# Embedding bags and two MLPs on one core: six chunks a slot, the first MLP by blocks, and the second by features

## The chip, the cores and the metric

The kernel runs on one core of a Trainium2 chip. The time is what the device takes for one execution, in microseconds; the profiled execution also has a span, from its first instruction to its last.

## The reference

There are 26 tables of 12,500 rows of 64 floats, a batch of 512, and 50 indices for each table and batch element.

```python
def _mlp(x, w1, b1, w2, b2):
    h = jax.nn.relu(x @ w1.T + b1)
    return jax.nn.relu(h @ w2.T + b2)
dense_x = _mlp(dense_features, d_w1, d_b1, d_w2, d_b2)      # 512 -> 512 -> 64
pooled = jax.vmap(lambda tbl, idx: jnp.take(tbl, idx, axis=0).sum(axis=1))(emb_tables, sparse_features)
features = jnp.concatenate([dense_x, transposed pooled], axis=1)
logits = _mlp(features, o_w1, o_b1, o_w2, o_b2)             # 1728 -> 512 -> 1
```

## The kernel before

Four tables (G) are read by GpSimd with indirect DMAs, 800 in 40 steps of 20. VectorE adds the steps (`add_gathered`, at the slots of the list `SUM_SLOT`). The other 22 (T) are summed by matmuls. An index is split into a high part (one of 128) and a low part (one of ROWS = 98). For each **pair** of batch elements VectorE compares both parts with a ramp, which gives one-hot matrices (`onehots`, L310, two instructions for a chunk of pairs); TensorE multiplies them into a 128 x 98 count matrix in PSUM (`count_group`, L459, a **group** of 5 pairs fills one of NCNT = 3 PSUM buffers), and ScalarE copies a group to SBUF (`copy_counts`, L407). TensorE then multiplies the counts with the table (`accumulate`, L478): 98 table rows, three bfloat16 parts each, so 294 matmuls for a **slot** of 128 batch elements. VectorE makes the three parts of the table piece by piece (`split_piece`, L325 and L327, seven pieces a table).

A table has four slots, 22 tables have 88. The 64 pairs of a slot are 13 groups in NC = 7 **chunks** (six of 10 pairs, one of 4). TensorE's order in a slot is: count chunk c of the next slot, accumulate piece c of this one (**burst** c), for c = 0 to 6. VectorE's order is written out in `table(t)`: at step p of slot k it builds the chunk that lies AHEAD = 3 chunks past the next slot's chunk p, and after it, by the dictionary `SPLIT_AT`, a split of a table piece, and by other constants a join of two half sums (L356), an index split, or an add of gathered rows. Slot 0 carries three splits, slots 1 and 2 one each, slot 3 two. There are NBUF = 4 one-hot buffers, so one-hots number n wait until TensorE has counted chunk n-4. All engines run their lists strictly in order.

The first MLP (L496) runs ahead of table 0, its products among the counts of the first groups. Loads are issued by the SP queue; the table loads wait for counts of TensorE's progress (`PACE`). Finished pooled sums of table pairs are spilled to memory, and loaded back (`BACK`) over a count buffer when the last slot starts; then the second MLP runs (L496 again, 13 feature blocks of 128 and the dense block).

## Time and profile before

| what | us |
|---|---|
| median of 3 runs | 1303.5 (1302.12 to 1303.95) |
| the profiled execution's own time | 1302.02 |
| its span | 1299.9 |
| first accumulating matmul | 35.5 |
| last accumulating matmul ends | 1241.4 |

The loop over the tables fills the time between the last two lines; ahead of it lie the first MLP and the first splits, behind it the second MLP. An engine's busy time is read against the stretch that it is taken from.

### The profile page before, as it was taken

The page shows a single profiled execution, that of the slowest core. Times are in us where ns is not written, and L with a number is a line of the kernel's source. Part 1 is how long each engine was busy: PE and PEld are TensorE (multiplying, and loading weights), DVE is VectorE, ACT ScalarE, POOL GpSimd, SP SyncE. Part 2 cuts the span into 40 slices and gives each one's busy share as a digit, 9 for nine tenths or more (in the row PEclk, how much of TensorE's full clock was granted, in tenths as well). Part 3 has the DMA queues.
Part 4 walks back from the last instruction along what each step waited for, and adds up shares of the span by engine and source line. Part 5 has one row for each costly group of instructions (what it writes and reads, how often), then busy time and mean ns, then how long its engine had stood idle before and what let it go on. Part 6 is the DMA issues. An engine that isn't in the chain of part 4 may idle for free.

```text
span 1299.9 us, 80337 instructions
## 1 busy us (share of the span) xinstructions
PE 1221.3 (94%) x37304; PEld 1055.7 (81%) x37304; DVE 1184.8 (91%) x1674; ACT 1065.6 (82%) x1177; POOL 950.5 (73%) x817
## 2 busy tenths in 40 slices
PE   7899999999999999999899999999999999999998
PEld 3788888888888888888788888888888898888843
DVE  5999999999999999999999999999999999999600
ACT  4788898988889888898888989889889898988601
POOL 7876778788777777887776777788777877788200
PEclk9999999999999999999999999999999999999999
DMA  7232433323234242433424333243342433323410
GB/s 210 52 108 56 109 76 93 101 76 101 74 104 108 62 110 54 113 95 75 108 53 112 88 80 97 75 109 83 85 109 60 110 77 92 102 76 83 160 39 1
DMA packets 83207, 116.14 MB, mean 89 GB/s; under 512 B 22527, under 2 KB 53459, under 8 KB 82876
## 3 DMA queue, kind: packets, MB, share of 16 engines
q1 hardware_dynamic: 57276, 84.74, 21.9%
q0 software_dynamic: 25600, 26.27, 10.4%
q8 instruction: 296, 4.85, 1.6%
q14 instruction: 35, 0.29, 0.1%
HBM read 108.30 MB, written 2.62 MB: 85 GB/s over the span
## 4 chain that ended last, share of the span: by engine, by line
PE 58%; DVE 33%; issue 8%; DMA 1%; ACT 1%; SPq 0%; DVEq 0%
PE ps_pooled L478 37%; DVE onehots L310 20%; PE ps_counts L459 16%; DVE table_rest L325 7%; PE ps_counts L496 4%; DVE table_last_part L327 2%; DVE gathered_added L342 2%; PE ps_pooled L496 2%; DVE pooled_stage L356 1%; DMA counts<-d_w1T 1%; ACT counts L407 0%; DVE gathered_pooled L347 0%; DVE lo_twice L295 0%; DVE hi_twice L292 0%; DVE quotient L289 0%
## 5 line engine op out<-in xcount | busy, mean ns | idle before, releaser
L407 ACT ACTIVATE counts<-ps_counts 128x980 bf16<-128x980 f32 (+1 forms) x1144 | 1044.9, 982 | 154.9 <-PE ps_counts L459 138.2
L279 POOL DMA_INDIRECT gathered_rows<-tables,gather_row x800 | 945.0, 1181 | 261.0 <-issue 242.7
L478 PE MATMUL ps_pooled<-counts,table_rest 128*64 128x128 bf16 x8624 | 843.1, 222 | 6.0 <-issue 5.7
L478 PE MATMUL ps_pooled<-counts,table_raw 128*64 128x128 bf16 x8624 | 822.4, 222 | 18.5 <-DVE table_last_part L327 14.0
L478 PE MATMUL ps_pooled<-counts,table_last_part 128*64 128x128 bf16 x8624 | 807.2, 220 | 5.5 <-issue 5.0
L478 PEld LDWEIGHTS ps_pooled<-counts,table_raw 128*64 128x64 bf16 x8624 | 716.7, 110 | 72.8 <-DVE table_last_part L327 17.0
L478 PEld LDWEIGHTS ps_pooled<-counts,table_rest 128*64 128x64 bf16 x8624 | 737.1, 110 | 8.5 <-issue 7.9
L478 PEld LDWEIGHTS ps_pooled<-counts,table_last_part 128*64 128x64 bf16 x8624 | 733.3, 111 | 6.9 <-issue 6.4
L310 DVE TENSOR_TENSOR onehots<-hi_twice,ramp 128x1280 bf16<-128x1280 bf16 (+1 forms) x616 | 468.5, 761 | 29.3 <-PE ps_counts L459 28.7
L459 PE MATMUL ps_counts<-onehots 50*128 50x98 bf16 x11264 | 367.5, 205 | 43.8 <-DVE onehots L310 36.0
L310 DVE TENSOR_TENSOR onehots<-lo_twice,ramp 128x980 bf16<-128x980 bf16 (+1 forms) x616 | 380.2, 617 | 0.0
L459 PEld LDWEIGHTS ps_counts<-onehots 50*128 50x128 bf16 x11264 | 272.6, 95 | 109.8 <-DVE onehots L310 43.7
L327 DVE TENSOR_TENSOR table_last_part<-table_rest 128x896 bf16<-128x896 f32 (+3 forms) x154 | 168.1, 1092 | 5.3
L325 DVE TENSOR_TENSOR table_rest<-table_raw 128x896 f32<-128x896 f32 (+3 forms) x154 | 166.7, 1082 | 0.0
L342 DVE TENSOR_TENSOR gathered_added<-gathered_added,gathered_rows 128x1280 f32<-128x1280 f32 x32 | 47.5, 1485 | 0.0
L411 ACT ACTIVATE counts<-ps_counts,bias_o 128x512 f32<-128x512 f32 x4 | 2.7, 687 | 49.1 <-PE ps_counts L496 49.1
L396 DVE COPY counts<-ps_counts 128x512 f32<-128x512 f32 x2 | 1.3, 686 | 38.4 <-PE ps_counts L491 38.4
L356 DVE TENSOR_TENSOR pooled_stage<-ps_pooled,half_sum 64x512 f32<-64x512 f32 x22 | 15.1, 688 | 20.2 <-ACT half_sum L418 19.6
L418 ACT ACTIVATE half_sum<-ps_pooled 64x512 f32<-64x512 f32 x22 | 13.0, 592 | 15.5 <-PE ps_pooled L478 15.0
L496 PE MATMUL ps_counts<-counts,gathered_rows 128*128 128x512 f32 x48 | 21.9, 592 | 0.0
L496 PE MATMUL ps_counts<-counts,table_raw 128*128 128x512 f32 x48 | 21.7, 601 | 0.0
L496 PEld LDWEIGHTS ps_counts<-counts,table_raw 128*128 128x128 f32 x48 | 8.8, 190 | 12.6 <-issue 12.6
(31 smaller groups left out, 115.8 us busy)
## 6 DMA issues: line engine op xcount, KB each, us to landing
table_raw<-tables SPq DMA_DIRECT2D x220, 224.0 KB
gathered_rows<-tables,gather_row POOLq DMA_INDIRECT x800
table_raw<-tables SPq DMA_DIRECT2D x44, 192.0 KB
table_raw<-tables SPq DMA_DIRECT2D x44, 168.0 KB
index<-bag_index SPq DMA_DIRECT2D x22, 128.0 KB
table_raw<-tables SPq DMA_DIRECT2D x88, 30.0 KB
pooled_spill<-pooled_stage SPq DMA_DIRECT2D x10, 256.0 KB
counts<-pooled_spill SPq DMA_DIRECT2D x1, 2560.0 KB, 13.4
```

The costliest lines, as they stand in the source:

```text
L279: nc.gpsimd.indirect_dma_start(g_buf[n % NGB][:, s, j, :], None, tables.rearrange("t v e -> (t v) e"), bass.IndirectOffsetOnAxis(g_row[:, ...
L310: last = nc.vector.tensor_tensor(dst[:, 0:m, :].rearrange("p m (w two) -> p m w two", two=2), src[:, col:col + m, :].unsqueeze(2).broadcas ...
L325: nc.vector.tensor_tensor(left, whole, first, ALU.subtract).then_inc(rest_ready, 1)
L327: nc.vector.tensor_tensor(last, left, second, ALU.subtract).then_inc(table_split, 1)
L342: nc.vector.tensor_tensor(g_acc[:, :, :, :], before[:, :, :, :], g_buf[n % NGB][:, :, :, :], ALU.add).then_inc(g_added, 1)
L356: nc.vector.tensor_tensor(stage[h, :], ps_acc[i][h, :], half_sum[h, :], ALU.add).then_inc(joined, 1)
L407: nc.scalar.activation(out, src, ACT.Copy).then_inc(counts_ready, 1)
L411: nc.scalar.activation(dst, ps, ACT.Relu, bias=bias).then_inc(mlp_used, 1)
L418: nc.scalar.activation(half_sum[i * HALF:(i + 1) * HALF, :], ps_acc[i][(1 - i) * HALF:(2 - i) * HALF, :], ACT.Copy).then_inc(half_ready, 1)
L459: last = nc.tensor.matmul(ps_cnt[x % NCNT][:, h, q * ROWS:(q + 1) * ROWS], oh_hi[ch % NBUF][j, o, :], oh_lo[ch % NBUF][j, o, :], start=Tru ...
L478: last = nc.tensor.matmul(ps_acc[t % 2][h:h + HALF, k * SLOT:(k + 1) * SLOT], part[x][:, w:w + E], cnt[:, l, :], start=(n < 2), stop=(n >= ...
L496: last = nc.tensor.matmul(ps, lhs, rhs, start=(start and k == 0), stop=(stop and k == len(pairs) - 1))
```

## The change

One-hots, counts and bursts go in six chunks a slot (five of 10 pairs, the last of 14, three groups); bursts end at rows 15, 30, 45, 60, 75 and 98, no longer at the seven pieces, which stay for loads and splits (their count is now NP). The first layer's inputs come in four blocks, each multiplied as it lands, and the gather indices come between them. In the second MLP the loop over features is the outer one, its loads are cut and spread, the transposes of the gathered tables move ahead of the last spilled feature, and the last layer's products lie among those of the layer before it.

```diff
-    CHUNK = 2 * GROUP
-    CHUNKS = [(q, min(CHUNK, PAIRS - q)) for q in range(0, PAIRS, CHUNK)]
+    CUTS = [*range(0, NG - 2, 2), NG]
+    CHUNKS = [(GROUPS[a][0], sum(m for _, m in GROUPS[a:b])) for a, b in zip(CUTS, CUTS[1:])]
+    BURST = [g * ROWS // NG for g in CUTS]
-    SPLIT_AT = {(1, 1): 0, (2, 2): 1, (3, 4): 2, (3, 5): 3, (0, 0): 4, (0, 1): 5, (0, 3): 6}
+    SPLIT_AT = {(1, 1): 0, (2, 1): 1, (3, 3): 2, (3, 5): 3, (0, 0): 4, (0, 1): 5, (0, 3): 6}
-    INDEX_AT = (1, 5)
+    INDEX_AT = (1, 4)
-    SUM_SLOT = [n * 11 // 5 + 2 for n in range(NSUM)]
+    SUM_SLOT = [n * 23 // 10 + 2 for n in range(NSUM)]
...
-            sp.wait_ge(g_added, adds_until(NSUM - 1))
-            sp.dma_start(w_b, o_w1T[E + KA * P:, :].rearrange("(k p) n -> p k n", p=P)).then_inc(weights_loaded, 16)
             sp.wait_ge(slot_done, (T - 1) * NSLOT)
-            sp.dma_start(w_a, o_w1T[E:E + KA * P, :].rearrange("(k p) n -> p k n", p=P)).then_inc(weights_loaded, 16)
+            for k in range(KA):
+                sp.wait_ge(group_ready, (T - 1) * GT + NG + (k + 1) * NG // 3)
+                sp.dma_start(w_a[:, k, :], o_w1T[E + k * P:E + (k + 1) * P, :]).then_inc(weights_loaded, 16)
             sp.wait_ge(slot_done, T * NSLOT - 1)
             sp.wait_ge(spilled, LATE * 16)
-            sp.dma_start(BACK, spill.rearrange("u p n -> p u n")).then_inc(back_loaded, 16)
+            for i in range(LATE // 2):
+                if i >= 2:
+                    wait_used(sp, (T - 1) * NP + 2 * i - 4)
+                sp.dma_start(BACK[:, 2 * i:2 * i + 2, :], spill[2 * i:2 * i + 2, :, :].rearrange("u p n -> p u n")
+                             ).then_inc(back_loaded[i], 16)
+            sp.wait_ge(g_added, adds_until(NSUM - 1))
+            sp.dma_start(w_b, o_w1T[E + KA * P:, :].rearrange("(k p) n -> p k n", p=P)).then_inc(weights_b_loaded, 16)
...
+            for n in range(NBUF):
+                onehots(0, n)
             dve.wait_ge(g_idx_loaded, 16)
...
-            for n in range(NC + AHEAD):
+            for n in range(NBUF, NC + AHEAD):
                 onehots(0, n)
...
+                for l in range(BURST[b], BURST[b + 1]):
+                    c = sum(l >= x for x in PIECE[1:])
+                    part = parts_of(t * NP + c)
+                    if k == 0 and l in (PIECE[c], BURST[b]):
+                        pe.wait_ge(table_split, t * NP + c + 1)
...
-                product(ps_acc[m % 2][:, :], [(w_d1[:, k, m * P:(m + 1) * P], xT[:, k, :]) for k in range(KD)])
+                for k in range(KD):
+                    if m == 0:
+                        pe.wait_ge(layer1_loaded[k], 2 * 16)
+                    product(ps_acc[m % 2][:, :], [(w_d1[:, k, m * P:(m + 1) * P], xT[:, k, :])],
+                            start=(k == 0), stop=(k == KD - 1))
+                    if m == 0 and k < 2:
+                        for n in range(2 * k, 2 * k + 2):
+                            count_group(0, n)
...
+            out_layer1(-1, start=True)
+            for k in range(LATE):
+                if k % 2 == 0:
+                    pe.wait_ge(back_loaded[k // 2], 16)
+                if k == KA:
+                    pe.wait_ge(weights_b_loaded, 16)
+                if k == LATE - 1:
+                    for x in range(NGF):
+                        transpose_gathered(x)
+                out_layer1(k)
             pe.wait_ge(joined, T)
             pe.wait_ge(feat_used, NGF)
             for m in range(KH):
                 c = slice(m * P, (m + 1) * P)
                 product(ps_cnt[m // 2][:, m % 2, :], [(w_feat[k][:, c], feat[k]) for k in range(LATE, KF)], start=False)
+                if m >= 1:
+                    pe.wait_ge(mlp_used, KH + 1 + m)
+                    out_layer2(m - 1)
             pe.wait_ge(mlp_used, 2 * KH + 1)
-            product(ps_acc[0][0:1, :], [(w_o2[:, k:k + 1], h_o[:, k, :]) for k in range(KH)])
+            out_layer2(KH - 1)
```

Three places show how the order moves. The first is VectorE in slot 0 of table 1, from step p = 2 to step p = 3, before:

```order
L310 TENSOR_TENSOR onehots<-hi_twice,ramp 128x1280 [waits group_ready]
L310 TENSOR_TENSOR onehots<-lo_twice,ramp 128x980
L356 TENSOR_TENSOR pooled_stage<-ps_pooled,half_sum 64x512 [waits half_ready]
L310 TENSOR_TENSOR onehots<-hi_twice,ramp 128x512 [waits group_ready]
L310 TENSOR_TENSOR onehots<-lo_twice,ramp 128x392
L325 TENSOR_TENSOR table_rest<-table_raw 128x768 [waits table_piece_used,table_loaded3]
L327 TENSOR_TENSOR table_last_part<-table_rest 128x768 [waits table_rest_ready]
L342 TENSOR_TENSOR gathered_added<-gathered_rows 128x1280 [waits gathered0,gathered1]
```

and now:

```order
L327 TENSOR_TENSOR onehots<-hi_twice,ramp 128x1792 [waits group_ready]
L327 TENSOR_TENSOR onehots<-lo_twice,ramp 128x1372
L373 TENSOR_TENSOR pooled_stage<-ps_pooled,half_sum 64x512 [waits half_ready]
L327 TENSOR_TENSOR onehots<-hi_twice,ramp 128x1280 [waits group_ready]
L327 TENSOR_TENSOR onehots<-lo_twice,ramp 128x980
L342 TENSOR_TENSOR table_rest<-table_raw 128x768 [waits table_piece_used,table_loaded3]
L344 TENSOR_TENSOR table_last_part<-table_rest 128x768 [waits table_rest_ready]
L359 TENSOR_TENSOR gathered_added<-gathered_rows 128x1280 [waits gathered0,gathered1]
```

The one-hots of 14 pairs (1792 and 1372 elements) come where those of 10 came, and 10 pairs stand where 4 stood, so that the last split of the table (768 elements) has ten more pairs of one-hots ahead of it.

The second is TensorE at the start of the program, before:

```order
L459 MATMUL ps_counts<-onehots 128x98 [waits onehot_ready]
L459 MATMUL ps_counts<-onehots 128x98 x9
L459 MATMUL ps_counts<-onehots 128x98 [waits onehot_ready]
L459 MATMUL ps_counts<-onehots 128x98 x9
L459 MATMUL ps_counts<-onehots 128x98 [waits onehot_ready]
L459 MATMUL ps_counts<-onehots 128x98 x9
L459 MATMUL ps_counts<-onehots 128x98 [waits counts_ready,onehot_ready]
L459 MATMUL ps_counts<-onehots 128x98 x9
L496 MATMUL ps_pooled<-counts 128x512 [waits layer1_loaded]
L496 MATMUL ps_pooled<-counts 128x512 x3
L459 MATMUL ps_counts<-onehots 128x98 [waits counts_ready,onehot_ready]
L459 MATMUL ps_counts<-onehots 128x98 x9
```

and now (L478 is the counting matmul, L516 the product):

```order
L516 MATMUL ps_pooled<-counts 128x512 [waits layer1_loaded0]
L478 MATMUL ps_counts<-onehots 128x98 [waits onehot_ready]
L478 MATMUL ps_counts<-onehots 128x98 x9
L478 MATMUL ps_counts<-onehots 128x98 [waits onehot_ready]
L478 MATMUL ps_counts<-onehots 128x98 x9
L516 MATMUL ps_pooled<-counts 128x512 [waits layer1_loaded1]
L478 MATMUL ps_counts<-onehots 128x98 [waits onehot_ready]
L478 MATMUL ps_counts<-onehots 128x98 x9
L478 MATMUL ps_counts<-onehots 128x98 [waits counts_ready,onehot_ready]
L478 MATMUL ps_counts<-onehots 128x98 x9
L516 MATMUL ps_pooled<-counts 128x512 [waits layer1_loaded2]
L516 MATMUL ps_pooled<-counts 128x512 [waits layer1_loaded3]
```

Three of the four products of the first output block no longer stand behind the last load; two stand ahead of groups that were counted first.

The third is the SP queue's end, before:

```order
L247 DMA gathered_rows<-o_w1T 128x7x512 [waits gathered_rows_added]
L249 DMA table_raw<-o_w1T 128x6x512 [waits slot_done]
L252 DMA counts<-pooled_spill 128x10x512 [waits spilled,slot_done]
L254 DMA logits<-half_sum 1x512 [waits mlp_used]
```

and now:

```order
L260 DMA table_raw<-o_w1T 128x512 [waits group_ready,slot_done]
L260 DMA table_raw<-o_w1T 128x512 [waits group_ready] x5
L266 DMA counts<-pooled_spill 128x2x512 [waits spilled,slot_done]
L266 DMA counts<-pooled_spill 128x2x512
L266 DMA counts<-pooled_spill 128x2x512 [waits table_piece_used] x3
L269 DMA gathered_rows<-o_w1T 128x7x512 [waits gathered_rows_added]
L271 DMA logits<-half_sum 1x512 [waits mlp_used]
```

The weights for the first six features have moved ahead of the gathered tables' last add, in six loads; the sums come back in five loads instead of one, and the other weights come last.

## Rows read from the trace of the kernel before

**Rows 1.** The page: busy time (share) per engine, the chain's shares, the copies of counts.

```profile
PE 1221.3 (94%) x37304; PEld 1055.7 (81%) x37304; DVE 1184.8 (91%) x1674; ACT 1065.6 (82%) x1177; POOL 950.5 (73%) x817
...
PE 58%; DVE 33%; issue 8%; DMA 1%; ACT 1%; SPq 0%; DVEq 0%
...
L407 ACT ACTIVATE counts<-ps_counts 128x980 bf16<-128x980 f32 (+1 forms) x1144 | 1044.9, 982 | 154.9 <-PE ps_counts L459 138.2
```

**Rows 2.** Windows: stretch, then busy us of PE, PEld, DVE, ACT, POOL; granted clock; DMA.

```profile
60.00:1200.00 1140.00, 1084.67 (x35152) 970.06 (x35147) 1115.04 (x1579) 1001.73 (x1105) 892.91 (x758) 0.99 0.34 89
...
1227.00:1232.00 5.00, 2.40 (x46) 2.40 (x47) 0.00 (x0) 0.00 (x0) 0.00 (x0) 0.70 1.05 391
```

**Rows 3.** Waits between 60 and 1214 us: total us, times, longest us.

```profile
PE ps_counts L459 <- DVE onehots L310: 24.0, 23, 1.7
...
DVE onehots L310 <- PE ps_counts L459: 17.2, 25, 1.6
...
PE ps_counts L459 <- ACT counts L407: 0.2, 1, 0.2
```

**Rows 4.** Timeline of VectorE in table 7: start us, duration us, instruction.

```profile
440.33 0.82 DVE L310 TENSOR_TENSOR onehots<-hi_twice,ramp 128x1280 bf16<-128x1280 bf16 x1
441.07 0.66 DVE L310 TENSOR_TENSOR onehots<-lo_twice,ramp 128x980 bf16<-128x980 bf16 x1
441.65 0.42 DVE L310 TENSOR_TENSOR onehots<-hi_twice,ramp 128x512 bf16<-128x512 bf16 x1
441.98 0.35 DVE L310 TENSOR_TENSOR onehots<-lo_twice,ramp 128x392 bf16<-128x392 bf16 x1
442.26 0.82 DVE L310 TENSOR_TENSOR onehots<-hi_twice,ramp 128x1280 bf16<-128x1280 bf16 x1
...
454.42 1.48 DVE L342 TENSOR_TENSOR gathered_added<-gathered_added,gathered_rows 128x1280 f32<-128x1280 f32 x1
455.82 0.82 DVE L310 TENSOR_TENSOR onehots<-hi_twice,ramp 128x1280 bf16<-128x1280 bf16 x1
```

**Rows 5.** Chain that ended last, around table 21's slot 1: start us, us, what.

```profile
1199.53 1.32 DVE onehots L310 x2
...
1200.90 0.62 PE ps_counts L459 x20
...
1208.80 1.46 PE ps_pooled L478 x48
...
1212.28 0.29 PE ps_counts L459 x8
1212.57 1.13 PE ps_pooled L478 x36
1213.70 0.56 PE ps_counts L459 x20
```

**Rows 6.** The same chain ahead of table 0.

```profile
2.16 8.88 DMA counts<-d_w1T
...
11.09 5.07 PE ps_pooled L496 x8
...
25.09 3.63 PE ps_pooled L496 x8
...
29.32 1.41 DVE onehots L310 x2
```

**Rows 7.** The same chain, from the last slot on.

```profile
1226.99 2.61 issue
1229.60 5.10 PE ps_pooled L478 x128
...
1241.43 39.33 PE ps_counts L496 x88
1280.77 0.45 PE ps_counts L491 x4
...
1282.67 10.55 PE ps_counts L496 x24
```

More of the change, by code:

```diff
@@ L50, in embedding_bag_mlp_program @@
     PIECE = [0, 14, 28, 41, LAST, 70, 86, ROWS]
-    PARTS = [[(0, P)] if PIECE[c + 1] <= LAST else [(0, P - 16), (P - 16, P - 1)] for c in range(NC)]
+    PARTS = [[(0, P)] if PIECE[c + 1] <= LAST else [(0, P - 16), (P - 16, P - 1)] for c in range(len(PIECE) - 1)]
+    NP = len(PARTS)
     WIDE = max(b - a for a, b in zip(PIECE, PIECE[1:])) * E
@@ L170, in embedding_bag_mlp_program @@
         spilled = sem("spilled")
-        back_loaded = sem("sums_loaded_back")
-        layer1_loaded = sem("layer1_loaded")
+        back_loaded = [sem(f"sums_loaded_back{i}") for i in range(LATE // 2)]
+        layer1_loaded = [sem(f"layer1_loaded{k}") for k in range(KD)]
         dense_loaded = sem("dense_loaded")
         weights_loaded = sem("weights_loaded")
+        weights_b_loaded = sem("weights_b_loaded")
         mlp_ready = sem("mlp_ready")
@@ L181, in groups_before @@
         def groups_before(s, c):
-            return s * NG + min(2 * c, NG)
+            return s * NG + CUTS[c]
         def loads_until(n):
-            return sum(2 * 16 * len(PARTS[x % NC]) for x in range(n % RAW, n + 1, RAW))
+            return sum(2 * 16 * len(PARTS[x % NP]) for x in range(n % RAW, n + 1, RAW))
         def adds_until(n):
@@ L230, in _ @@
                     sp.dma_start(dst, src).then_inc(dense_loaded, 16)
-            for c in range(NC):
+            for c in range(NP):
                 if c == TAIL:
@@ L448, in count_group @@
                 q0, m = GROUPS[g]
[L449 removed]
+                c = CHUNK_OF[g]
                 ch = k * NC + c
@@ L472, in accumulate @@
                     pe.wait_ge(counts_ready, t * GT + (k + 1) * NG)
-                for l in range(PIECE[c], PIECE[c + 1]):
+                for l in range(BURST[b], BURST[b + 1]):
[3 more added lines that the diff above has]
+                        pe.wait_ge(table_split, t * NP + c + 1)
                     for x in range(3):
@@ L480, in accumulate @@
                                                 start=(n < 2), stop=(n >= 3 * ROWS - 2))
-                if c == NC - 1:
-                    last.then_inc(slot_done, 1)
-                elif k == NSLOT - 1:
-                    last.then_inc(piece_used, 1)
+                    if l == ROWS - 1:
+                        last.then_inc(slot_done, 1)
+                    elif k == NSLOT - 1 and l == PIECE[c + 1] - 1:
+                        last.then_inc(piece_used, 1)
             def transpose_gathered(x):
@@ L498, in product @@
                     last.then_inc(mlp_ready, 1)
-            for n in range(4):
-                count_group(0, n)
-            pe.wait_ge(layer1_loaded, 2 * 16)
             for m in range(KH):
@@ L505, in _ @@
                     pe.wait_ge(mlp_used, m - 1)
-                product(ps_acc[m % 2][:, :], [(w_d1[:, k, m * P:(m + 1) * P], xT[:, k, :]) for k in range(KD)])
+                for k in range(KD):
+                    if m == 0:
[5 more added lines that the diff above has]
+                            count_group(0, n)
                 for n in range(4 + 2 * m, 6 + 2 * m):
@@ L517, in _ @@
                     for c in range(NC):
-                        for g in range(2 * c, min(2 * c + 2, NG)):
+                        for g in range(CUTS[c], CUTS[c + 1]):
                             n = (k + 1) * NG + g
@@ L524, in _, with out_layer1, out_layer2 @@
                         accumulate(t, k, c)
-            pe.wait_ge(weights_loaded, 3 * 16)
-            pe.wait_ge(back_loaded, 16)
-            pe.wait_ge(counts_ready, T * GT)
-            for m in range(KH):
-                c = slice(m * P, (m + 1) * P)
-                product(ps_cnt[m // 2][:, m % 2, :],
-                        [(w_dense[:, c], dense_x[:, :])] + [(w_feat[k][:, c], feat[k]) for k in range(LATE)], stop=False)
-            for x in range(NGF):
-                transpose_gathered(x)
+            def out_layer1(k, start=False, stop=False):
+                lhs, rhs = (w_feat[k], feat[k]) if k >= 0 else (w_dense, dense_x[:, :])
+                for m in range(KH):
+                    product(ps_cnt[m // 2][:, m % 2, :], [(lhs[:, m * P:(m + 1) * P], rhs)], start=start, stop=stop)
+            def out_layer2(m):
+                product(ps_acc[0][0:1, :], [(w_o2[:, m:m + 1], h_o[:, m, :])], start=(m == 0), stop=(m == KH - 1))
+            pe.wait_ge(weights_loaded, (KA + 1) * 16)
+            pe.wait_ge(counts_ready, T * GT)
+            out_layer1(-1, start=True)
[8 more added lines that the diff above has]
+                out_layer1(k)
             pe.wait_ge(joined, T)
```

57 lines of the change are left out of this document (29 added, 28 removed).

## The prediction

> **What bounds the kernel now.** I began with the page: TensorE is busy 94% of the span, VectorE 91%, and the chain that ended last runs over TensorE for 58% and VectorE for 33% [rows 1]. That names two engines and settles nothing, so I took the stretch of the tables alone, 60 to 1200 us. There VectorE is busy 1115 of 1140 us, 98%, TensorE 1085 [rows 2]. The waits of that stretch fit: VectorE waits for TensorE's counts 17.2 us in all, for a free one-hot buffer, and TensorE waits 24.0 us for one-hots alone [rows 3]. So VectorE is the bound of the loop, and its only real idle time is those 17.2 us. TensorE gets ahead nowhere for long: it stands in slot 0, which carries three splits and a join for VectorE, and runs at its own pace in the other three.
>
> TensorE's pace comes from the chain behind the last such stall: from 1200.90 to 1213.70, 12.8 us for a slot [rows 5], of which 0.07 is the restart (0.62 for the first 20 counting matmuls, 0.56 for the later ones). Four slots are 50.9 us. A table takes (1226.8 - 35.5) / 22 = 54.2 us, and the difference is what VectorE costs. Hence the way to count: find when VectorE passes the last split of the last table (at 1199.53, where the chain goes on with one-hots [rows 5]), then add two slots of TensorE, the last slot, and the second MLP. I shift each of these.
>
> **Ahead of table 0: -8.0.** The chain goes from the last load of the first MLP (2.16 + 8.88, landed at 11.04) over products to 29.32, where VectorE may build the last one-hots before the splits; it then works without a stop [rows 6]. Now only one block of four stands behind the last landing. The bytes are the same, so I let it land at 11.04 again; 3.63 us for four blocks [rows 6] is 0.91 for one, so the first output is done near 12.0, say 12.3, where it was 16.16: -3.8. Besides, the last one-hots before the splits are now number 8, which wants groups 8 and 9, counted behind the third output block, where number 9 wanted groups 10 and 11, behind the fourth: one block less, 3.63 + 0.56 = 4.2. Together -8.0. VectorE next asks for group 12, behind four splits; TensorE reaches it behind one more output block and the second layer. The two come out close, so this cover is thin, and a microsecond or two hangs on it. Bounds: -4.2 if eight loads land so much later that the first part is lost, -8.3 if the block's product follows the landing at once.
>
> **One-hots: -11.8.** From start to start the instructions of 10 pairs take 0.74 and 0.58, those of 4 pairs 0.33 and 0.28 [rows 4]. By the durations, 768 elements more cost 0.82 - 0.42 = 0.40, so 0.52 ns each; 1280 elements are 0.67, and 0.07 is left as the fixed part from start to start. Merging 4 into 14 keeps the elements and drops two fixed parts, 0.14 a slot; 84 slots lie ahead of that last split. No row shows an instruction of 1792 elements; the two sizes that are shown lie on one line with 0.07, and if the fixed part were what the duration holds, 0.82 - 0.67 = 0.15, the term would be -25. Below, it can be nothing only if the larger form ran slower per element, which nothing shows. The Trainium skill, "VectorE: DVE Perf Modes", section on the TRN2 errata, gives an instruction from SBUF 58 cycles plus its elements over the mode's rate, and says beside it that a single operation measures about 150 fixed cycles. By 58 cycles (60 ns at the page's 0.96 GHz) this term would be an estimated -10, by 150 (156 ns) -26. The trace's starts side with the first, its durations with the second, and starts are what add up on a full engine.
>
> **VectorE's waits: -13.2.** One-hots n wait for chunk n-4. That limit is three bursts of TensorE, about 3 x 1.82 = 5.5 us before and 3 x 2.08 = 6.2 now. It was met in slot 3, just behind the quick chunk of 4 pairs. Per slot TensorE gains more than VectorE: a burst of 48 matmuls takes 1.46 and one of 36 1.13, so 27.5 ns each and 0.14 fixed, and 20 and 8 counting matmuls 0.56 and 0.29, so 0.09 fixed [rows 5]; one burst less saves 0.23 against VectorE's 0.14. VectorE therefore arrives in slot 3 some 0.3 us less ahead, and the limit is 0.7 further off: about 1.0 us of room, against waits that are 0.7 us in the mean and 1.6 at most [rows 3]. I leave 4 of the 17.2 us; the bounds are 0 and all of it.
>
> **Adds: -2.8.** With steps of 2.3 slots, 36 steps fall before slot 84, not 38; an add takes 1.40 from start to start [rows 4]. The three late ones run in the last slot, where VectorE has nothing else.
>
> **The split's place: +0.8.** Ten more pairs stand ahead of the table's last split: 0.61 becomes 1.79 between them, +1.18. Behind it, TensorE waited 1.37 for the next slot's one-hots [rows 5]; these are now built, and 12 table rows are left, 36 x 0.0275 = 1.0: -0.4.
>
> **TensorE's own saving: -0.5.** 0.23 x 88 = 20 us of TensorE are off the path: at 50.0 us a table it has more than 3 us to spare. If VectorE had that much room too, all of it would count. Only two slots lie behind the last stall.
>
> **The last slot: -3.5.** At 1226.99 TensorE is 7 matmuls into it; it ends at 1241.43 [rows 7]. 294 matmuls at 27.5 ns are 8.1 us, and it took 14.6: 6.5 us are lost in an "issue" gap of 2.61, in 128 matmuls that take 5.10 where 3.52 were due, and in what follows. From 1227 to 1232 the DMA engines are full (1.05): three large loads are under way together. The granted clock is 0.70 there [rows 2], so part of the stretch was at the lower level, 1.2 GHz, behind the 2.61 us in which TensorE stood. TensorE waits for nothing that the profile shows, so I take it that its instructions come late over the same engines. Now 1.5 MB of weights are in before, but the sums (2.5 MB) still come within the slot, and 1.8 MB behind them. I give back about half; bounds 0 and -6.5.
>
> **The second MLP: -1.45.** From 1281.22 to 1282.67 TensorE stands behind VectorE's copies of the transposes [rows 7]; they now lie behind four products of 39.33 / 44 = 0.89. Taking the features outermost changes no count of products; the early products of the last layer fill no gap, since TensorE has none there but the one before the last of them, which stays: 0. The sums and weights of later features have many times 3.6 us; without that cover each load would cost its landing.
>
> **Sum.** 8.0 + 11.8 + 13.2 + 2.8 - 0.8 + 0.5 + 3.5 + 1.45 = 40.5. The profiled execution took 1302.0, so 1261.5; the median was 1.5 above it, so 1263.
>
> **The rivals.**
> A, as above: 1263, 1255 to 1271. Chance 0.60.
> B, VectorE's waits stay: buffers come back in chunks, and the 14-pair chunk comes back late. For it: some waits follow stalls of TensorE that nothing here touches. Against it: the room worked out above. 1263 + 13.2 = 1276. Chance 0.20.
> C, the loads gain nothing: the last slot stalls as before and the eight first loads land late, 1263 + 3.5 + 3.8 = 1270. For it: the sums still fill the DMA engines. Chance 0.08.
> D, the fixed part is that of the durations: 1263 - 13 = 1250. Against it: the starts. The larger figure of the Trainium skill, above, would put it here. Chance 0.05.
> E, slower: the third group of the last burst finds no free PSUM buffer. With three buffers it needs the copy of the burst before finished; a copy lasts 0.98 [rows 1]. Two copies of 0.9 apart fill 1.8 of a burst of 1.94, so the second ends about 0.4 into the next burst, and the third group is due at 0.45: room for almost nothing. If each slot waited w, TensorE would need 50.0 + 4w a table, and with the 3.2 us in slot 0 kept, it would be above 54.2 from w = 0.25 on; the gains outside the loop (13.5 us) cover up to w = 0.4. A whole copy, 0.98, gives 3.0 x 21 = 63 more than before less 13.5: about 1350. Against it: TensorE waited for copies 0.2 us in all [rows 3], and a short wait comes off slack first. Chance 0.05, and 0.02 for no change.
>
> **Numbers.** 0.2%, 2.6 us, is about what a measurement can tell from no change. A, B, C and D are faster, E slower: 0.93, 0.02, 0.05. The range takes in all of A, B and C and leaves D and E out: 1253 to 1281.
>
> **What the new profile should show.** VectorE's waits for counts between 60 and 1180 us near 4 (B: 17); one-hots of 1792 elements 1.00 from start to start and those of 1372 0.79; the first split at 22.7, not 30.6; the last slot 11 us long; no gap behind the transposes; TensorE waiting for copies under 5 us (E: 80 or more). I am wrong most likely in the waits, which I read from a mean, and in the last slot, where the cause of the gaps is inferred.

## The result: 0.8% faster

The changed kernel took 1292.96 us in the median of 4 runs (1289.59 to 1295.24), the kernel before, on the same chip, 1302.81 (1300.94 to 1303.95). The ratio is 0.9917, 95% interval 0.9891 to 0.9944. The forecast was 1263, range 1253 to 1281: right in its sign, and wrong by 30 us.

The page of the changed kernel: busy us (share) of each engine, the chain's shares, and the copies of counts.

```profile
PE 1220.1 (95%) x37304; PEld 1059.5 (82%) x37304; DVE 1173.2 (91%) x1498; ACT 1073.7 (83%) x1177; POOL 981.3 (76%) x817
...
PE 51%; DVE 25%; POOL 13%; issue 10%; DMA 1%; ACT 0%; POOLq 0%; SPq 0%; DVEq 0%
...
L426 ACT ACTIVATE counts<-ps_counts 128x980 bf16<-128x980 f32 (+1 forms) x1144 | 1053.1, 979 | 142.1 <-PE ps_counts L478 113.5
```

Against [rows 1] VectorE works 11.6 us less. TensorE does the same work in the same time, and GpSimd (POOL) is now on the chain. The span fell by 12.4 us, from 1299.9 to 1287.5. Where it fell can be read from the times of the first split and of the accumulating matmuls:

| stretch | before | after | change | forecast |
|---|---|---|---|---|
| start to first split | 30.64 | 23.19 | -7.45 | -8.0 |
| first split to last slot's first matmul | 1195.96 | 1195.43 | -0.5 | -27.5 |
| last slot | 14.83 | 11.90 | -2.9 | -3.5 |
| behind it | 58.5 | 56.9 | -1.5 | -1.45 |

Three of four lines came out near what was worked out. The loop, for which five terms of the sum added up to 27.5, gave half a microsecond by these marks. The first mark is VectorE's. Read at TensorE, the first accumulating matmul moved from 35.5 to 32.3 and the first of table 1 from 91.9 to 85.7, and tables 1 to 20 then took 1093.4 us where they had taken 1094.6. Most of the head's gain is thus in hand when table 1 starts, and twenty tables add 1.2. The stretch of the loop (columns as in [rows 2]):

```profile
60.00:1200.00 1140.00, 1086.86 (x35215) 977.10 (x35213) 1104.30 (x1411) 1011.28 (x1107) 902.85 (x737) 1.00 0.35 89
```

VectorE is busy 10.7 us less, TensorE 2.2 more. The waits from 60 to 1214 us, of TensorE and of VectorE, total us, times and longest us:

```profile
PE ps_pooled L498 <- issue: 24.4, 65, 1.0
PE ps_counts L478 <- issue: 11.0, 23, 1.1
PE ps_pooled L498 <- DVE table_last_part L344: 10.3, 9, 2.0
PE ps_counts L478 <- DVE onehots L327: 3.4, 4, 2.1
PE ps_counts L478 <- ACT counts L426: 1.7, 3, 0.8
...
DVE onehots L327 <- PE ps_counts L478: 29.6, 40, 1.8
```

The same question to the kernel before, with the rows that its group of waits left out:

```profile
PE ps_pooled L478 <- DVE table_last_part L327: 14.0, 18, 1.0
PE ps_pooled L478 <- issue: 10.5, 25, 1.0
PE ps_counts L459 <- issue: 3.9, 7, 0.8
```

TensorE's waits for one-hots fell from 24.0 [rows 3] to 3.4 us, just as VectorE's shorter work should make them. But its "issue" waits, in which nothing that the profile records holds it, rose from 14.4 to 35.4. The sum of all its waits is 52.6 before and 50.8 after. VectorE waits for TensorE more, not less: 29.6 us instead of 17.2.

**What the issue waits are.** In the records they have a period. Measured from one matmul's start to the next, 116 of the changed kernel's 131 pauses over 0.25 us (60 to 1200 us) stand 126 matmul records apart, or a multiple of that. I call the matmuls between two such places a block. The queue that carries instructions moves 296 packets and 4.85 MB in both kernels, 16,384 bytes a packet. The Trainium skill, "Trainium Architecture — The Big Picture", section "The software stack", says that an instruction has 64 bytes; by that a packet is 256 of them, and the trace agrees: 126 matmuls with a weight load each are 252, beside the waits. In both kernels such a pause ends about 1.4 us behind the landing of a packet, which itself takes 1.1. So these are moments in which TensorE's next instructions have just come in. In the kernel before, 50 of 279 blocks between 60 and 1200 us began with a pause over 0.25 us; in the changed one 116 of 280. My reading is that a stall behind VectorE lets the packets get ahead: where a block began without a pause, the last packet had landed 1.9 us earlier in the median before (3.5 and more in one of twenty), and 1.5 us earlier now. With fewer such stalls the lead stays near the 1.4 us that a packet needs, and a late packet stops TensorE.

I call this theory S: the supply of instructions takes what VectorE gives back. The rival is the prediction's: VectorE is the bound.

### The profile page after: what moved, and what is told of

Same layout as the page of the kernel before. It is cut to its first block, busy times and chain, and to the rows that moved or that the text cites. A ratio compares the mean times of both kernels' runs of the same rounds, so it can differ in the third digit from the quotient of the medians.

```text
span 1287.5 us, 80178 instructions
## 1 busy us (share of the span) xinstructions
PE 1220.1 (95%) x37304; PEld 1059.5 (82%) x37304; DVE 1173.2 (91%) x1498; ACT 1073.7 (83%) x1177; POOL 981.3 (76%) x817
## 3 DMA queue, kind: packets, MB, share of 16 engines
q8 instruction: 296, 4.85, 1.6%
## 4 chain that ended last, share of the span: by engine, by line
PE 51%; DVE 25%; POOL 13%; issue 10%; DMA 1%; ACT 0%; POOLq 0%; SPq 0%; DVEq 0%
PE ps_pooled L498 34%; DVE onehots L327 15%; PE ps_counts L478 14%; POOL gathered_rows L296 13%; DVE table_rest L342 6%; DVE table_last_part L344 2%; PE ps_counts L516 2%; PE ps_pooled L516 1%; DVE gathered_added L359 1%; DVE pooled_stage L373 1%; DMA gathered_rows<-o_w1T 1%; DVE gathered_pooled L364 0%; ACT counts L426 0%; DMA counts<-d_w1T 0%; DMA gathered_rows<-tables,gather_row 0%
## 5 line engine op out<-in xcount | busy, mean ns | idle before, releaser
L296 POOL DMA_INDIRECT gathered_rows<-tables,gather_row x800 | 975.9, 1220 | 262.3 <-issue 242.9
L498 PE MATMUL ps_pooled<-counts,table_rest 128*64 128x128 bf16 x8624 | 829.0, 221 | 8.8 <-issue 7.9
L498 PEld LDWEIGHTS ps_pooled<-counts,table_rest 128*64 128x64 bf16 x8624 | 726.4, 110 | 17.5 <-issue 16.3
L327 DVE TENSOR_TENSOR onehots<-hi_twice,ramp 128x1280 bf16<-128x1280 bf16 x528 | 456.6, 865 | 35.2 <-PE ps_counts L478 33.7
L478 PE MATMUL ps_counts<-onehots 50*128 50x98 bf16 x11264 | 357.1, 205 | 18.1 <-issue 11.0
L327 DVE TENSOR_TENSOR onehots<-lo_twice,ramp 128x980 bf16<-128x980 bf16 x528 | 368.2, 697 | 0.0
L478 PEld LDWEIGHTS ps_counts<-onehots 50*128 50x128 bf16 x11264 | 273.1, 94 | 78.1 <-issue 19.0
L516 PE MATMUL ps_counts<-counts,gathered_rows 128*128 128x512 f32 x48 | 21.7, 594 | 1.0 <-DMA gathered_rows<-o_w1T 1.0
L516 PE MATMUL ps_pooled<-counts 128*128 128x512 f32 x32 | 17.2, 674 | 5.3 <-DMA counts<-d_w1T 5.3
L516 PE MATMUL ps_counts<-counts,table_raw 128*128 128x512 f32 x48 | 20.9, 594 | 0.0
L516 PEld LDWEIGHTS ps_counts<-counts,gathered_rows 128*128 128x128 f32 x48 | 9.0, 190 | 12.3 <-issue 12.3
L516 PEld LDWEIGHTS ps_counts<-counts,table_raw 128*128 128x128 f32 x48 | 9.0, 190 | 11.8 <-issue 11.8
```

The costliest lines, as they stand in the source:

```text
L296: nc.gpsimd.indirect_dma_start(g_buf[n % NGB][:, s, j, :], None, tables.rearrange("t v e -> (t v) e"), bass.IndirectOffsetOnAxis(g_row[:, ...
L327: last = nc.vector.tensor_tensor(dst[:, 0:m, :].rearrange("p m (w two) -> p m w two", two=2), src[:, col:col + m, :].unsqueeze(2).broadcas ...
L478: last = nc.tensor.matmul(ps_cnt[x % NCNT][:, h, q * ROWS:(q + 1) * ROWS], oh_hi[ch % NBUF][j, o, :], oh_lo[ch % NBUF][j, o, :], start=Tru ...
L498: last = nc.tensor.matmul(ps_acc[t % 2][h:h + HALF, k * SLOT:(k + 1) * SLOT], part[x][:, w:w + E], cnt[:, l, :], start=(n < 2), stop=(n >= ...
L516: last = nc.tensor.matmul(ps, lhs, rhs, start=(start and k == 0), stop=(stop and k == len(pairs) - 1))
```

## The experiments

**The two halves of the change.** `loop_only` has the new loop and the old first MLP, load order and second MLP; `ends_only` the reverse.

The core of the first, against the changed kernel (`ends_only` is the kernel before with the lines marked - here):

```diff
-            for k in range(KD):
-                for dst, src in ((xT, dense_T), (w_d1, d_w1T)):
-                    sp.dma_start(dst[:, k, :], src[k * P:(k + 1) * P, :]).then_inc(layer1_loaded[k], 16)
+            for dst, src in ((xT, dense_T), (w_d1, d_w1T)):
+                sp.dma_start(dst, src.rearrange("(k p) n -> p k n", p=P)).then_inc(layer1_loaded, 16)
...
+            sp.wait_ge(g_added, adds_until(NSUM - 1))
+            sp.dma_start(w_b, o_w1T[E + KA * P:, :].rearrange("(k p) n -> p k n", p=P)).then_inc(weights_loaded, 16)
             sp.wait_ge(slot_done, (T - 1) * NSLOT)
-            for k in range(KA):
-                sp.wait_ge(group_ready, (T - 1) * GT + NG + (k + 1) * NG // 3)
-                sp.dma_start(w_a[:, k, :], o_w1T[E + k * P:E + (k + 1) * P, :]).then_inc(weights_loaded, 16)
+            sp.dma_start(w_a, o_w1T[E:E + KA * P, :].rearrange("(k p) n -> p k n", p=P)).then_inc(weights_loaded, 16)
```

> The changed loop (six chunks, new places of the splits, SUM_SLOT) with the first MLP, its loads and the second MLP as before. Theory S (supply): TensorE's 'issue' waits, which end about 1.4 us behind an instruction packet of 16 KB, take what VectorE gives back; the loop from table 1 on then gains next to nothing, and this kernel is within 5 us of before (1298 to 1303). Theory P (the prediction's steps): the loop alone is worth 27 us, about 1276. Theory E: the loop is slower by itself and the ends hide it: above 1303.

> The old loop with the new first MLP, its loads and the new second MLP with paced loads. Both theories S and P: the head is worth about 7.5 us if it shifts VectorE, the last slot and the second MLP 4 to 5, so 1290 to 1292. If TensorE and not VectorE sets the loop's end, the head is worth only TensorE's own earlier start, 3.3 us, and the result is near 1295.

`loop_only` took 1326.78 us, ratio 1.0192 (1.0168 to 1.0215): slower. `ends_only` took 1289.12, ratio 0.9902 (0.9879 to 0.9926): as much as the whole change, without the new loop. It gets there by other parts. Its first split comes at 28.05, 2.6 us earlier and not 7.45: the prediction's second reason for the early split (the last one-hots ahead of it want groups that are counted sooner) fails without the six chunks. Its loop is 3.8 us shorter than before, its last slot 4.7 and the part behind it 2.8. Why the loop alone loses stands at the end of its chain: start us, us, what.

```profile
1238.31 2.37 DMA gathered_rows<-tables,gather_row
1240.70 1.50 DVE gathered_added L351
1242.22 0.40 SPq L256
1242.66 11.35 DMA table_raw<-o_w1T
1254.01 6.80 issue
1260.81 39.57 PE ps_counts L506 x80
```

Accumulation had ended at 1219.2, 22 us earlier than in the kernel before. Part of that is the last slot, which took 8.5 us where it had taken 14.8. Both windows show why (columns as in [rows 2]; the first is of `loop_only`, the second of the kernel before):

```profile
1210.60:1219.20 8.60, 8.53 (x294) 8.29 (x294) 1.55 (x1) 0.00 (x1) 6.68 (x7) 1.00 0.16 32
1226.60:1241.40 14.80, 10.27 (x301) 9.74 (x297) 0.00 (x0) 0.00 (x0) 0.00 (x0) 0.88 0.82 302
```

With the weights and sums held back the DMA engines were busy 16% of the slot, not 82%, and the slot fell nearly to the 8.1 us of its matmuls. Where little was loaded (12 to 16%: `loop_only`, `less_vector_before`, `loop_only_early`) this slot takes 8.5, 8.6 and 9.8 us, beside full loads (79 to 82%: `ends_only`, the changed kernel, the one before) 10.1, 11.9 and 14.8. So the loads account for the loss, but the share alone does not set its size. The other part is the loop. From the first split to the last slot it took 1183.2 here. Six chunks took 1195.4 in the changed kernel, 1192.1, 1195.4 and 1191.4 in `after_again`, `pad_late` and `loop_only_early` (all below, with the same loop but for an instruction or the steps of the adds); seven chunks took 1196.0, 1192.2 in `ends_only` and 1192.7 in `ends_quarter`. So the new loop may be worth some microseconds; the profiles of one loop differ by more than that, and in none of them is it worth 27.

The old load order puts all weights of the second MLP behind the last gathered add, and that now comes late. `loop_only_early` puts the adds back to steps of 2.2 slots:

```diff
-    SUM_SLOT = [n * 23 // 10 + 2 for n in range(NSUM)]
+    SUM_SLOT = [n * 11 // 5 + 2 for n in range(NSUM)]
```

> loop_only, the changed loop of six bursts between the old first MLP, old load order and old second MLP, but with the gathered adds at steps of 2.2 slots as before. loop_only took 1326.8, because the old order of loads puts the weights of the second MLP behind the last add, whose gather came at 1239 us. Theory: that is all of its loss, and the loop itself is worth 0 to 5 us: the last gather at 1215 to 1220, time 1295 to 1304. Prediction's terms for the loop (one-hots 11.8, waits 13.2): 1277. If the loop itself cost something: above 1308.

It took 1311.05, ratio 1.0086 (1.0058 to 1.0115): 16 us back, yet slower than the 1295 to 1304 expected. The last gather ends at 1225.0, where the kernel before had it at 1212.9, and 80.7 us lie behind the accumulation, which ended at 1227.3, instead of 58.5. The loss is not in the loop but in the wait for the gathers, as the section on the hardware tells.

**Less work for VectorE.** From table 10 on the second instruction of each split is left out (the third part of the table is stale there), in the changed kernel and in the one before:

```diff
+                if n >= 10 * NP:      # NC in the kernel before
+                    nc.vector.tensor_tensor(left, whole, first, ALU.subtract).then_inc(table_split, 1)
+                    return
```

> The changed kernel; from table 10 on VectorE leaves out the second instruction of every split (the table's last part is not made), 7 x 1.02 us a table. Tables 1 to 9 beside tables 11 to 20 of the same run. Theory P (VectorE is the bound of the loop): the late tables fall from 54 us to TensorE's own 50.7. Theory S: VectorE's waits for counts grow by the 7 us, TensorE's issue waits stay or grow, and a late table still takes more than 53 us.

> The kernel before, but from table 10 on the second instruction of each split is left out (the middle third of the table's value is then stale), 7 x 1.02 = 7.1 us of VectorE a table. Prediction's theory, VectorE is the bound of the loop of the kernel before and TensorE alone would need 50.9 us a table: later tables fall from 54.7 to 50.9 or a little above, 12 x 3.8 = 45 us, time about 1258. Theory S, the supply of TensorE's instructions holds the loop at nearly the same pace: VectorE's stall in slot 0 goes and issue waits take its place, later tables 53.5 to 54.5, time 1290 to 1300.

`less_vector_late`: 1282.71, ratio 0.9847 (0.9809 to 0.9884). Its tables 11 to 20 take 54.1 us in the mean, against 54.6 in the changed kernel; 7.1 us a table were taken from VectorE. What became of them, from 660 to 1140 us:

```profile
DVE onehots L327 <- PE ps_counts L481: 68.0, 84, 2.0
...
PE ps_pooled L501 <- issue: 13.4, 34, 1.2
PE ps_counts L481 <- issue: 4.5, 11, 0.6
```

VectorE waits 68 us in 480 with nothing to do, and TensorE waits for it no more; only issue waits are left, and one for ScalarE of 0.8. Even the 0.5 us a table is not sure: the same loop has 54.1 in `loop_only` and 54.9 in `loop_only_early`. `less_vector_before`: 1303.29, ratio 1.0019 (0.9993 to 1.0045). Its tables 11 to 20 take 53.5, where the kernel before needs 54.9 and the two others with the old loop 54.8. So VectorE did hold the old loop, but by 1.4 us a table, not by the 3 to 4 that the prediction gave it. (The time, which I had at 1290 to 1300 by theory S, did not fall: the last gather ended at 1220.2, and the weights came behind it.)

From 660 to 1140 us TensorE is left with issue waits alone, and 45 of 120 blocks begin with a pause, where the kernel before has 28 of 118: with the stalls behind VectorE gone, more packets are late, in the old loop too. A wait is counted from the modelled end of the last matmul, some 0.2 us behind its start. From start to start these 45 pauses (over 0.25 us) cost 2.4 us a table, and what is left, 51 us, is the prediction's 50.9 for TensorE alone. In `less_vector_late` the pauses cost 3.3 us a table (issue waits of 17.9 us in the window, against 12.1). Why the new loop has more of them than the old, with VectorE out of the way in both, was not tried.

**More instructions, no more work.** `pad_late` set a wait for a semaphore long reached ahead of every second table row, from table 10 on; `events_late` sets two:

```diff
                     if k == 0 and l in (PIECE[c], BURST[b]):
                         pe.wait_ge(table_split, t * NP + c + 1)
+                    elif t >= 10 and l % 2:
+                        pe.wait_ge(table_split, 1); pe.wait_ge(constants, 1)   # pad_late: the first alone
```

> The changed kernel, but from table 10 on TensorE is given one more instruction ahead of every second table row's three matmuls: a wait for a semaphore that has long been reached. About 190 instructions more a table on some 3,620, 5%; nothing is left out. Theory S, the supply of instructions sets TensorE's pace: the gaps now come every 119 to 122 matmul records instead of every 126, and later tables take up to 5% more, 56 to 57.4 us instead of 54.7, time 1305 to 1325. Rival, each such wait only costs what it costs at its place: gaps stay few at the block borders and small ones stand at each wait; if they cost nothing there, the time is that of the changed kernel, 1293. Prediction's theory, VectorE is the bound: no change either.

> pad_late's question again, in a form that does put instructions into the stream: from table 10 on two waits for long reached semaphores ahead of every second table row's matmuls, one of which becomes an instruction of its own (192 a table on about 3,620, 5.3%). Nothing is left out. Theory S, the supply of instructions holds TensorE: 9 more packets of 16,384 bytes (305, not 296), gaps at the block borders larger than before, later tables 1 to 2.9 us longer (55.7 to 57.5), time 1302 to 1325. Rival, they cost a few ns each at their place and the supply has room: under 0.5 us a table, under 1296.

`pad_late` took 1287.65, ratio 0.9899 (0.9864 to 0.9935), and tested nothing: 296 packets moved as before, so the wait did not become an instruction of its own. It is in effect one more run of the changed kernel. `events_late` took 1379.19, ratio 1.0608 (1.0577 to 1.0640), with 305 packets. The 9 added ones are 2,304 instructions by the count above, 192 for each of 12 tables, which are the added waits. Tables 11 to 20 take 62.4 us. TensorE's waits from 660 to 1140 us:

```profile
PE ps_pooled L500 <- issue: 45.7, 67, 1.7
PE ps_counts L478 <- issue: 21.6, 35, 1.1
PE ps_counts L478 <- ACT counts L426: 1.5, 2, 0.7
```

And the matmuls around the largest one (start us, us, instruction, idle before it):

```profile
711.02 0.22 PE L500 MATMUL ps_pooled<-counts,table_last_part 128*64 128x128 bf16 x1
711.07 0.22 PE L500 MATMUL ps_pooled<-counts,table_raw 128*64 128x128 bf16 x1
712.80 0.24 PE L500 MATMUL ps_pooled<-counts,table_rest 128*64 128x128 bf16 x1 [1.51 <-issue]
...
712.89 0.22 PE L500 MATMUL ps_pooled<-counts,table_raw 128*64 128x128 bf16 x1
...
713.16 0.22 PE L500 MATMUL ps_pooled<-counts,table_rest 128*64 128x128 bf16 x1
```

From 660 to 1140 us the pauses stand 119 or 120 records apart in 100 of 107 cases, no longer 126, as theory S demanded: the block has the same number of instructions, 12 to 14 of which are now the added ones. Nearly every block begins with a pause. Between the pauses the matmuls run as fast as ever: in the stretch some 8,600 steps between accumulating matmuls take 27.2 ns in the mean, as in `after_again`, and every second table row has an added wait. So the instructions cost nothing that shows at their place. The size was not foreseen: 192 instructions on some 3,400 a table are 5.6%, and the table grew by 15%. With a pause in nearly every block a packet follows the last one after 4.4 us, where the mean was 4.1 in the changed kernel run beside it (`after_again`, 1289.54; its tables 11 to 20 take 54.4).

**What makes packets late.** `both_late` leaves out the second split instruction and the table loads from table 10 on (tables are then stale); `few_gathers_late` fetches one gather a step instead of 20 from step 18 on.

```diff
-                    for p0, p1 in PARTS[c]:
+                    for p0, p1 in PARTS[c] if t < 10 else []:            # both_late
-                for x in range(GN):
+                for x in range(GN if n < 18 else 1):                      # few_gathers_late
```

> As less_vector_late, and from table 10 on no table is loaded any more (the buffers keep what they hold). Theory S with contention (instruction packets are late because table loads fill the DMA engines): the issue waits of the late half fall below a third of the early half's and a late table takes 51 us. Theory S with a fixed latency: the issue waits stay, and a late table takes more than 53 us as in less_vector_late.

> The changed kernel, but from step 18 of GpSimd on (about the last table's third of the first half) each step fetches the rows of one indirect DMA instead of 20; the rest of those rows is left out of the sums. What it tells apart: whether the descriptors of the gathers are what makes TensorE's instruction packets late. Theory S1, gathers matter: later tables take 53.0 instead of 54.7 us and TensorE's issue waits of 660 to 1140 us fall to under 10 us; time 1275 or less. Theory S2, the packets are late by their own turn (landing and next request take as long as TensorE needs for 256 instructions) and only the table loads add to it: later tables take 54.2 to 54.7, time 1285 to 1292, a few microseconds of it from the end, where fewer gathers are left.

`both_late`: 1273.54, ratio 0.9776 (0.9744 to 0.9809). Its tables 11 to 20 take 52.6, 1.5 less than with the split instruction alone left out, and this is what is left of the waits (660 to 1140 us):

```profile
PE ps_pooled L501 <- issue: 4.3, 17, 0.5
PE ps_counts L481 <- issue: 1.7, 3, 0.8
```

Here 6.0 us stand where `less_vector_late` had 17.9: two thirds of the issue waits go with the table loads. Against its own first half (11.0 us from 100 to 580, VectorE's work and the loads still whole) it is not the fall below a third that was expected, and 52.6 is not 51: the loads are the larger part, not all. `few_gathers_late`: 1278.19, ratio 0.9827 (0.9796 to 0.9858); tables 11 to 20 take 53.9, and the issue waits are 7.0 us against 13.4 in the changed kernel and 14.9 in its own first half. That lies between the two theories. The gathers may be a part, but 0.5 to 0.7 us a table is no more than the means of one loop differ by from run to run (54.1 to 54.9), so it is not shown.

**Smaller loads.** Each half piece is loaded in two by partitions, at points of its own, in both loops.

```diff
-    PACE = [[16, 22], [28, 34], ...
+    PACE = [[[14, 17], [20, 22]], [[26, 29], [32, 34]], ...
```

> The changed kernel with each half of a table piece's load cut in two by partitions, each of the two released at a point of its own between the old ones; bytes the same, instructions of SyncE more, nothing left out. Theory S2a, it is the burst of a half piece (about 0.33 MB at once) that holds up the instruction packet that comes in its time: TensorE's issue waits between 60 and 1160 us fall from 57 to 35 or less, later tables to 54.0, time 1278 to 1283. Theory S2b, the loads slow the packets by their sum or not at all: issue waits 50 to 60, time 1290 to 1295. Prediction's theory (VectorE bounds the loop): no change, 1293.

> The old loop of seven bursts with the new first MLP, late loads and second MLP (ends_only), and the loads cut in two by partitions as in quarter_loads; nothing left out. S2a: below ends_only's 1289 by 5 us or more, though less than quarter_loads gains, since the old loop's stall in slot 0 gives the packets a lead already: 1280 to 1285. S2b: 1287 to 1292, no change.

`quarter_loads` took 1283.78, ratio 0.9864 (0.984 to 0.9888); `ends_quarter` 1291.66, ratio 0.9939 (0.9918 to 0.996). The first looked like a gain of 9 us, so it was run again beside the changed kernel on one chip:

> quarter_loads unaltered, beside the changed kernel on one chip. Theory, loads in smaller bursts delay fewer packets: 5 to 10 us under the changed kernel, as before (1284). Rival, its earlier lead was the chip's or the run's: within 3 us of it.

> The changed kernel unaltered, on the same chip as the three others, to compare them with it: 1288 to 1293 by its earlier runs.

1289.48 and 1289.54: no difference. The issue waits from 60 to 1160 us, which the smaller loads were to cut, are 29.4 and 28.9 us (by the profile's count the changed kernel first had 33.6, not the 57 of the expectation, and `quarter_loads` 23.3). The lead belonged to the chip or the run. It also shows that a program's time differs by some 5 us from one chip or run to the next; a few microseconds mean something only between kernels that ran together on one chip.

**The steps of the gathered adds.** `quarter_early` has 2.2 slots, `quarter_mid` 2.25 (`n * 9 // 4 + 2`), both with the smaller loads.

> quarter_loads with the gathered adds at steps of 2.2 slots again, as in the kernel before, in place of 2.3; nothing left out. In quarter_loads the chain that ended last runs over GpSimd's gathers to 1238 us, the last add and the load of the last weights, landed at 1248.8, while the accumulation ended at 1220.7. Theory: VectorE has room for two more adds in the loop, the last gather ends near 1220, and the end comes 4 to 6 us earlier: 1278 to 1280. Rival, GpSimd's own pace holds the gathers, or the adds are VectorE's bound as the prediction had it (+2.8): 1283 to 1287.

> quarter_loads with the gathered adds at steps of 2.25 slots, between 2.2 (where VectorE stood for a late gather and the tables behind it lost some 13 us) and 2.3 (where the last weights land late). Theory, the last gather ends some 7 us earlier and VectorE meets no late gather: 1279 to 1282. Rival, GpSimd's own pace is above 2.25 slots too, and VectorE stands: 1285 to 1295.

`quarter_early` took 1292.00, ratio 0.9935 (0.991 to 0.996). VectorE met a gather that had not landed (590 to 720 us), and stood with everything queued behind it:

```profile
DVE gathered_added L360 <- DMA gathered_rows<-tables,gather_row: 5.2, 1, 5.2
```

The two tables there take 58.4 and 64.1 us, 13 more than two usual ones. This wait is 5.2 of it; the rest is not explained. `quarter_mid` has no such wait and took 1284.62, ratio 0.9881 (0.9857 to 0.9905), 4.9 us under the changed kernel beside it (ratio 0.992, 0.9889 to 0.9951); 1279 to 1282 was expected. The span behind the accumulation is 55.7 us instead of 58.4, since the last weights are no longer awaited: the last gather ends at 1234.8, not at 1243.3. The intervals overlap, so that it beats the changed kernel is likely, not shown.

## Why the prediction was wrong

**The step that failed** is the first: "VectorE is the bound of the loop", with TensorE's 20 us "off the path: at 50.0 us a table it has more than 3 us to spare". I took TensorE's need from the quick stretches of one slot, where packets had a lead, and set all of the difference to 54.2 down to VectorE. (The 54.2 is itself too low: 1226.8 is where the last slot starts, so the stretch holds 21.75 tables, and a table took 54.8.) `less_vector_before` measures VectorE's hold at 1.4 us a table: with VectorE out of the way a table still takes 53.5, not 50.9. Behind VectorE stood a second bound, nearly as tight: the issue waits. They were in the profile, 14.4 us between 60 and 1214, and I used such a gap for the last slot alone.

- **One-hots (-11.8)**: the size per instruction was right. Instructions of 1792 elements start 1.01 apart (I said 1.00), those of 1372 elements 0.78 (0.79):

```profile
1197.23 1.09 DVE L327 TENSOR_TENSOR onehots<-hi_twice,ramp 128x1792 bf16<-128x1792 bf16 x1
1198.24 0.87 DVE L327 TENSOR_TENSOR onehots<-lo_twice,ramp 128x1372 bf16<-128x1372 bf16 x1
1199.02 0.82 DVE L327 TENSOR_TENSOR onehots<-hi_twice,ramp 128x1280 bf16<-128x1280 bf16 x1
```

  VectorE saved 10.7 us of busy time. Next to nothing of it reached the loop's end: TensorE's waits for one-hots fell by 20.6 us and its issue waits rose by 21.0.
- **VectorE's waits (-13.2)**: they rose from 17.2 to 29.6. They are no cost of their own: in `less_vector_late` VectorE waits 68 us in 480, and no table is longer for it. That they rose because counts are late when TensorE pauses is my reading; no run shows it apart. This was outside rival B too, which kept them at 17.
- **Adds, the split's place, TensorE's own (-2.8, +0.8, -0.5)**: all within the loop that gave 0.5 in all; none can be told apart. (The fixed part of a burst's counts is 0.11 by its rows, 0.56 - 20 x 0.0225, not 0.09; nothing hangs on it.) The split's wait fell from 14.0 to 10.3 us.
- **Ahead of table 0 (-8.0)**: right at VectorE's first split, -7.45, with 6.2 left at the start of table 1. It is not worked out from the head alone: with the old chunks the first split gains 2.6. The first output block ended at 12.9, where I had 12.3; of the chain (start us, us, what):

```profile
10.98 1.91 PE ps_pooled L516 x4
...
21.27 0.57 PE ps_counts L478 x20
21.87 1.41 DVE onehots L327 x2
```

- **The last slot (-3.5)**: -2.9, 11.9 us instead of the 11 I named. The cause given there (instructions that come late over busy DMA engines) fits: with little loaded beside it the slot takes 8.5 to 9.8 us. It is at work in the whole loop too.
- **The second MLP (-1.45)**: -1.5. The transposes are followed by products at once. In their place stands a wait for the last weights, of about 1 us at 1255.8, that I had not seen:

```profile
1246.47 1.50 DVE gathered_added L359
1247.99 7.79 DMA gathered_rows<-o_w1T
1255.78 0.14 issue
1255.92 10.54 PE ps_counts L516 x24
1266.45 0.87 PE ps_counts L511 x8
1267.33 8.59 PE ps_counts L516 x20
```

- **Rival E** (the third group without a buffer): wrong, TensorE waited 1.7 us for copies in all. None of the rivals had the supply of instructions as a bound of the loop.

The head, the last slot and the second MLP sum to 11.9 us of the span's 12.4. `ends_only` gains as much with the old loop, but by other parts, so the near agreement of three terms with their forecasts is better than the terms deserve: the head's needs the new chunks, and the last slot's and the second MLP's move by 1.8 and 1.3 us when the loop and the steps of the adds go back.

What stays open: why a packet that comes late makes the next one later. In the changed kernel its transfer starts 1.2 us behind the last block's first matmul as a rule, and 1.7 where TensorE then pauses for it. With that, 1.1 for the transfer and 1.4 from landing to use, a block costs 3.7 us in the one case and 4.2 in the other. These add up, but no run here moves one of the three alone.

## What to carry to other kernels

Before an engine is called the bound, its rival's floor is to be taken from a whole loop, with every wait counted that has no name; and the cheap way to know is to take work from the supposed bound and look at the period. On an engine that issues small instructions back to back, look whether the unnamed gaps have a constant distance in instructions: then the stream of instructions is likely a bound. Here more instructions slowed it and less traffic beside them sped it up; fewer instructions were not tried. When a wait vanishes, add up all waits of the engine behind it: if the sum stays, the gain has only changed its name. And a sum of terms that fits in three places of four is not thereby shown: take the change apart and look at the same places.

## What the runs showed of the hardware

- TensorE's instructions arrive during the run in packets of 16,384 bytes. At the pace of an undisturbed slot (12.8 us for its 422 matmuls) it uses a packet's 126 up in 3.8 us, hardly slower than the 3.7 us worked out above; 5.6% more instructions made a table 15% longer.
- The last slot, 294 matmuls, took 14.8 us in the kernel before, beside loads that kept the DMA engines 82% busy, and 8.5 us in `loop_only` at 16%. The granted clock was 0.88 in the first and 1.00 in the second, and the matmuls' busy time 10.3 and 8.5 us, so about 1.7 of the 6.3 us lie in the matmuls themselves.
- GpSimd's indirect DMAs took longer beside the new loop. For 800 of them the page has busy us and mean ns, in the kernel before, `ends_only`, the changed kernel and `loop_only_early`:

```profile
L279 POOL DMA_INDIRECT gathered_rows<-tables,gather_row x800 | 945.0, 1181 | 261.0 <-issue 242.7
```

```profile
L288 POOL DMA_INDIRECT gathered_rows<-tables,gather_row x800 | 948.2, 1185 | 253.1 <-issue 243.0
```

```profile
L296 POOL DMA_INDIRECT gathered_rows<-tables,gather_row x800 | 975.9, 1220 | 262.3 <-issue 242.9
```

```profile
L288 POOL DMA_INDIRECT gathered_rows<-tables,gather_row x800 | 973.5, 1217 | 244.6 <-issue 243.5
```

  Of the kernels that fetch all 800, the four with seven chunks had a mean of 1175 to 1198 ns, the twelve with six 1211 to 1229. A step of 20, with 0.30 between two, is 29.7 us before and 30.5 after; 2.2 slots of 13.66 us are 30.1 and 2.25 are 30.7. So the steps of 2.2 that fitted the old loop no longer hold in the new one, and this is where the late last gather of `loop_only_early` and VectorE's wait in `quarter_early` come from. Why the gathers got longer was not tried.
